# Second mixture's router by two maxima with a tie rule, and its scatters in four runs

### What does this kernel compute?

```python
xn = _layernorm(x, axis=-1)
x = x + _L1_attn_ref(xn, ...) + _L1_ffn_ref(xn, Wg, W11, W12, W2)

def _L1_ffn_ref(x, Wg, W11, W12, W2):          # E, K = 8, 2
    gate_scores = jax.nn.softmax(x @ Wg, axis=-1)
    topk_scores, topk_idx = jax.lax.top_k(gate_scores, K)
    topk_scores = topk_scores / (topk_scores.sum(-1, keepdims=True) + 1e-08)
    gate = jnp.einsum('bsh,ehi->bsei', x, W11)
    value = jnp.einsum('bsh,ehi->bsei', x, W12)
    fused = gate * jax.nn.sigmoid(gate) * value
    expert_out = jnp.einsum('bsei,eih->bseh', fused, W2)
    gathered = jnp.take_along_axis(expert_out, topk_idx[..., None], axis=2)
    out = jnp.sum(topk_scores[..., None] * gathered, axis=2)
```

### What was edited?

The router of the second mixture no longer ranks. It takes the maximum over the experts, marks all that equal it, multiplies the marks by 8 - place (by_place, filled once by eight memsets on GpSimd at the start), takes the maximum again and marks the one that equals it; it subtracts 2 from that probability and does the same once more. The router of the first mixture ranks as before (rank_all). The 32 scatters go in four runs instead of two: 12 in round 2 and 12 in round 3 at the old place (send0), and 4 after the key and query casts that follow each of them (send1).

```diff
+        by_place = sb("by_place", [P, 8])
...
-        POOL1 = steps1("kh1' qh1' kh0 qh0 kl0 kl1' send0")
+        POOL1 = steps1("kh1' qh1' send1 kh0 qh0 kl0 kl1' send0")
...
-        ONCE = {"send": range(MOE_FROM - B, MOE_FROM), "cm": (ROUNDS - 1,)}
+        SENDS = {(("send", 0), 2): range(0, 12), (("send", 1), 3): range(12, 16),
+                 (("send", 0), 3): range(16, 28), (("send", 1), 4): range(28, 32)}
...
+            for e in range(E1):
+                pool.memset(by_place[:, e:e + 1], float(E1 - e)).then_inc(pool_chain, 1)
+                count[0] += 1
...
-            def send(b):
+            def send(some):
 
                 pool.wait_ge(routed, 1)
                 pool.wait_ge(slots_cleared, 48)
-                for t in range(TB * b, TB * (b + 1)):
-                    for k in range(2):
-                        if t:
-                            pool.wait_ge(dispatched[k], 16 * t)
-                        pool.indirect_dma_start(
-                            by_expert[:, :], bass.IndirectOffsetOnAxis(idx[:, t, k:k + 1], 0), XM[:, t, :], None,
-                            bounds_check=SLOTS - 1, oob_is_err=False).then_inc(dispatched[k], 16)
+                for n in some:
+                    t, k = n // 2, n % 2
+                    if t:
+                        pool.wait_ge(dispatched[k], 16 * t)
+                    pool.indirect_dma_start(
+                        by_expert[:, :], bass.IndirectOffsetOnAxis(idx[:, t, k:k + 1], 0), XM[:, t, :], None,
+                        bounds_check=SLOTS - 1, oob_is_err=False).then_inc(dispatched[k], 16)
                 for k in range(2):
-                    pool.wait_ge(dispatched[k], 16 * TB * (b + 1))
+                    pool.wait_ge(dispatched[k], 16 * ((some[-1] + 1) // 2))
...
+            def two_largest(e_, p_, rows):
+
+                left, places = gc[:, 0, :].rearrange("p (t e) -> p t e", e=E1), gc[:, 1, :].rearrange("p (t e) -> p t e", e=E1)
+                earliest = by_place[:, :].unsqueeze(1).broadcast_to([P, NT, E1])
+                values = p_
+                for k in range(2):
+                    link(dve.tensor_reduce(lgx[:, :], values, AX.X, ALU.max))
+                    yield
+                    link(dve.tensor_tensor(places, values, rows(lgx[:, :]), ALU.is_equal))
+                    yield
+                    link(dve.tensor_tensor(places, places, earliest, ALU.mult))
+                    yield
+                    link(dve.tensor_reduce(lgx[:, :], places, AX.X, ALU.max))
+                    yield
+                    picked = (sel[:, :, :], left)[k]
+                    link(dve.tensor_tensor(picked, places, rows(lgx[:, :]), ALU.is_equal))
+                    yield
+                    if k == 0:
+                        link(dve.scalar_tensor_tensor(left, sel[:, :, :], -2.0, p_, ALU.mult, ALU.add))
+                        yield
+                        values = left
+                dve.tensor_tensor(sel[:, :, :], sel[:, :, :], left, ALU.add).then_inc(chosen, 1)
+                dve.wait_ge(chosen, 1)
+                yield
+                link(dve.tensor_tensor(e_, p_, sel[:, :, :], ALU.mult))
+                yield
...
-                cmp = gc[:, 0:n, 0:NT * n].rearrange("p f (t e) -> p f t e", e=n)
-                link(dve.memset(gc[:, 0:n, 0:NT * n], 0.0))
-                yield
-                for f in range(n):
...
-                    if f + 1 < n:
-                        yield
-                link(ins)
-                yield
...
                 if layer:
-                    dve.tensor_scalar(sel[:, :, :], rank[:, :, 0:n], 1.5, None, ALU.is_lt).then_inc(chosen, 1)
-                    yield
-                link(dve.scalar_tensor_tensor(e_, rank[:, :, 0:n], 1.5, p_, ALU.is_lt, ALU.mult))
-                yield
+                    yield from two_largest(e_, p_, rows)
+                else:
+                    rank_all(n, e_, p_)
```

More of the change, by code:

```diff
@@ L520, in rounds @@
                             yield item, r
-                    elif item[0] in ONCE:
-                        if r in ONCE[item[0]]:
+                    elif item[0] == "send":
+                        if (item, r) in SENDS:
+                            yield item, r
+                    elif item[0] == "cm":
+                        if r == ROUNDS - 1:
                             yield item, r
@@ L557, in counts @@
             for item, r in rounds(steps):
-                if item[0] == "gate" or item[0] in ONCE:
+                if item[0] in ("gate", "send", "cm"):
                     continue
@@ L956, in _ @@
                     after(pool, *last)
-                    send(r - ONCE[kind][0])
+                    send(SENDS[item, r])
                     continue
@@ L1556, in _, with rank_all, other @@
             dve.tensor_tensor(X[:, :, :], X[:, :, :], XN[:, :, :], ALU.add).then_inc(x_plus, 1)
+            def rank_all(n, e_, p_):
+                cmp = gc[:, 0:n, 0:NT * n].rearrange("p f (t e) -> p f t e", e=n)
+                link(dve.memset(gc[:, 0:n, 0:NT * n], 0.0))
+                for f in range(n):
+                    def other(k):
+                        return p_[:, :, f:f + 1].broadcast_to([P, NT, k])
+                    if f + 1 < n:
+                        ins = dve.tensor_tensor(cmp[:, f, :, f + 1:n], other(n - 1 - f), p_[:, :, f + 1:n],
+                                                ALU.is_ge)
+                    if f:
+                        ins = dve.tensor_tensor(cmp[:, f, :, 0:f], other(f), p_[:, :, 0:f], ALU.is_gt)
+                link(ins)
+                link(dve.tensor_reduce(rank[:, :, 0:n].rearrange("p t e -> p t e"),
+                                       gc[:, 0:n, 0:NT * n].rearrange("p f (t e) -> p t e f", e=n), AX.X, ALU.add))
+                link(dve.scalar_tensor_tensor(e_, rank[:, :, 0:n], 1.5, p_, ALU.is_lt, ALU.mult))
@@ L1592, in gate @@
                 yield
-                cmp = gc[:, 0:n, 0:NT * n].rearrange("p f (t e) -> p f t e", e=n)
-                link(dve.memset(gc[:, 0:n, 0:NT * n], 0.0))
-                yield
-                for f in range(n):
-                    def other(k):
-                        return p_[:, :, f:f + 1].broadcast_to([P, NT, k])
-                    if f + 1 < n:
[L1601 to L1605, removed]
-                        yield
-                link(ins)
-                yield
-                link(dve.tensor_reduce(rank[:, :, 0:n].rearrange("p t e -> p t e"),
-                                       gc[:, 0:n, 0:NT * n].rearrange("p f (t e) -> p t e f", e=n), AX.X, ALU.add))
-                yield
                 if layer:
-                    dve.tensor_scalar(sel[:, :, :], rank[:, :, 0:n], 1.5, None, ALU.is_lt).then_inc(chosen, 1)
-                    yield
-                link(dve.scalar_tensor_tensor(e_, rank[:, :, 0:n], 1.5, p_, ALU.is_lt, ALU.mult))
-                yield
+                    yield from two_largest(e_, p_, rows)
+                else:
+                    rank_all(n, e_, p_)
                 link(dve.tensor_reduce(lgx[:, :], e_, AX.X, ALU.add))
```

### What did one profiled run look like?

One profiled execution on the slowest core, in us unless ns is written; L12 is line 12 of the kernel. 1 busy time (PEld: TensorE's weight loads), 2 busy tenths in 40 slices (PEclk: granted clock), 3 DMA queues, 4 the chain that ended last, 5 costly groups with the idle time before them and its releaser, 6 DMA issues. The chain is left out here.

```text
span 1424.7 us, 26501 instructions
## 1 busy us (share of the span) xinstructions
PE 1297.9 (91%) x8834; PEld 988.7 (69%) x8834; DVE 1084.0 (76%) x3372; ACT 758.7 (53%) x1647; POOL 344.0 (24%) x456
## 2 busy tenths in 40 slices
PE   4389999999999999979976889799999999999996
PEld 2267777777777777655644667578888888888775
DVE  5988888989898888453247767587777887777766
ACT  3316555555556464534333555466666666666663
POOL 4501111111101001100006165433221233333353
PEclk9589999999999999989998999999999999999999
DMA  2000000000000000010001210202221012220012
GB/s 102 1 1 1 1 1 1 2 1 1 1 1 1 2 1 1 7 40 0 0 0 56 67 42 24 66 1 61 60 61 42 27 53 61 61 60 9 9 35 56
DMA packets 39554, 36.21 MB, mean 25 GB/s; under 512 B 2304, under 2 KB 38144, under 8 KB 39168
## 3 DMA queue, kind: packets, MB, share of 16 engines
q1 hardware_dynamic: 37376, 30.36, 7.1%
q0 software_dynamic: 2048, 4.20, 1.0%
HBM read 26.17 MB, written 8.39 MB: 24 GB/s over the span
## 5 line engine op out<-in xcount | busy, mean ns | idle before, releaser
L1091 ACT ACTIVATE pe_<-PS 128x512 f32<-128x512 f32 (+3 forms) x384 | 175.9, 488 | 138.9 <-PE PS L2074 134.5
L1159 ACT ACTIVATE PN<-PS,NM 128x128 f32<-128x128 f32 (+7 forms) x256 | 189.2, 740 | 84.1 <-DVE NM L1782 52.8
L1782 DVE CUSTOM_DVE_ANT_0 PS<-PS,mask_row 128x128 f32<-128x128 f32 (+7 forms) x256 | 194.0, 765 | 42.8 <-PE PS L2225 39.8
L2232 PE MATMUL PS<-ident,PN 128*128 128x128 f32 x1152 | 178.3, 277 | 12.1 <-DVE pe_ L1790 7.8
L2232 PEld LDWEIGHTS PS<-ident,PN 128*128 128x128 f32 x1152 | 137.1, 142 | 52.2 <-issue 32.5
L2224 PE MATMUL PS<-KA,QA 128*128 128x512 f32 (+3 forms) x384 | 158.3, 413 | 10.9 <-ACT PN L1159 5.6
L2054 PE MATMUL PS<-kta,qta 128*128 128x512 f32 (+3 forms) x384 | 149.0, 414 | 10.7 <-DVE tmqs L1481 6.7
L2074 PE MATMUL PS<-qtb,kta 128*128 128x512 f32 (+3 forms) x384 | 133.0, 385 | 0.9 <-ACT pe_ L1091 0.9
L2225 PE MATMUL PS<-KB,QA 128*128 128x512 f32 (+3 forms) x384 | 128.8, 348 | 0.0
L879 POOL TENSOR_SCALAR_AFFINE_SELECT pe_<-pe_ 128x512 f32<-128x512 f32 x64 | 41.1, 642 | 362.6 <-ACT pe_ L1091 362.6
L972 POOL CAST KA<-RAW 64x512 fp32r<-64x512 f32 x64 | 39.3, 614 | 368.1 <-DVE RAW L1804 341.9
(11 more groups left out here) (298 smaller groups left out, 2926.8 us busy)
## 6 DMA issues: line engine op xcount, KB each, us to landing
W<-w SPq DMA_DIRECT2D x40, 384.0 KB, 4.1
W<-by_expert SPq DMA_DIRECT2D x10, 256.0 KB, 4.9
expert_out<-YS SPq DMA_DIRECT2D x10, 256.0 KB, 2.3
W<-w SPq DMA_DIRECT2D x1, 2508.0 KB, 10.8
by_expert<-WOZ SPq DMA_DIRECT2D x2, 1024.0 KB, 6.8
W<-w SPq DMA_DIRECT2D x1, 1536.0 KB, 5.9
X<-x SPq DMA_DIRECT2D x2, 512.0 KB, 4.8
out<-X SPq DMA_DIRECT2D x2, 512.0 KB, 3.2
```

Of the source, the lines that this page charges most:

```text
L1091: act.activation(pe_[:, h, n % 2, 0:w], PS[:, 4 + h % 2, 0:w], ACT.Exp, scale=HD0 ** -0.5)\
L1159: act.activation(prob_rows(u, r), scores_of(u), ACT.Exp, bias=NM[:, u:u + 1], scale=-1.0, accum_out=SM[:, r % 2, u:u + 1]).then_inc(score_ ...
L1782: dve.tensor_tensor_reduce(scores_of(u), scores_of(u), mask_row[:, S - w:S], -HD1 ** -0.5, -MASKED, ALU.add, ALU.min, NM[:, u:u + 1]).then ...
L2232: ins = pe.transpose(PS[:, ring_bank[item, r], (j - 4 * k) * P:(j - 4 * k + 1) * P], prob_rows(u, r)[:, j * P:(j + 1) * P], ident[:, :])
```

### How fast was the old version?

| | us | share of the span |
|---|---|---|
| median of three runs | 1425.39 | |
| the profiled execution's own time | 1426.45 | |
| its span | 1424.7 | |
| TensorE matmul busy | 1297.9 | 91% |
| VectorE busy | 1084.0 | 76% |
| ScalarE busy | 758.7 | 53% |
| GpSimd busy | 344.0 | 24% |

### What did the forecast say?

The prediction took TensorE to bound the kernel around the change. Its terms, 13 (casts) + 2 (clock) + 5 (router) - 0.5 (memsets) = 19.5 us, gave 1406.0 us, with a range of 1401 to 1413.

### Faster or slower?

Run time went down by 0.7%.

The changed kernel takes 1414.88 us, the median of four runs (1414.01 to 1416.55), beside 1424.94 us of the kernel before. The ratio is 0.993, with a 95% interval of 0.9916 to 0.9945: faster by 0.7%, about 10 us, where 19.5 were forecast. The span of the profiled execution is 1414.0 us for 1424.7.

What follows compares the result with a forecast made beforehand.

Steps and rivals of the forecast that it cites:

- The earlier casts: Second attention, scatter rounds: twelve scatters first start GpSimd's casts some 7 us earlier; 6 to 7 us a round, 13 together.
- The four scatters behind the casts: GpSimd's idle gap before the next key copy: they take 6 to 7 us, may hold next casts about 1 us.
- The clock: TensorE in the two scatter rounds: 2 of the 3.8 us that clock and longer busy time could return.
- The router: Second mixture's router on VectorE: thirteen short steps, about 4 us for 9 or 10; 5 us off TensorE's wait.
- The eight small memsets: GpSimd in the prologue: eight small memsets add perhaps 0.5 us.
- The rival: Both rounds: four scatters delay second-half keys more than earlier casts win, router's wait moves to ScalarE; near 1429 us, chance 0.02.

Runs made afterwards that it cites:

- the router alone: The kernel before with only its second router changed to two maxima, the 32 scatters still in two runs of 16: 1424.34 us, ratio 0.9985.

### Why was the prediction wrong?

The direction was right, and so was the mechanism by which the scatters' order wins time; the router's was not. The gain was forecast twice as large: 19.5 us to 1406.0, with a range from 1401, where 10 were measured (1414.88 beside 1424.94 us) and the range ended at 1413.

**The earlier casts, forecast at 6 to 7 us a round: near.** With twelve scatters in place of sixteen ahead of them, GpSimd's casts began 20.1 us after the first scatter in place of 26.9, and 20.4 in place of 25.8 in the second round, 6.8 and 5.4 us less. TensorE's two waits for the copies to RAW in those rounds, 7.3 and 6.2 us, disappeared (0.9 us on a ScalarE copy was left in the second).

**The four scatters behind the casts, forecast to hold back the next casts "by about 1 us": here it failed, and this is the main cause of the missing gain.** They held them by 2.4 us, in both rounds. Part of that is their length: 7.6 us from the query cast's end at 843.6 to the next key cast at 851.2, the wait of 1.4 us for the last transfer included, where 6 to 7 were forecast. Part is the room: GpSimd had idled there until VectorE's copy to RAW ended, 5.8 us behind the query cast, but 0.76 us of that was this copy's own wait for TensorE, late from its stall. With the stall gone the copy came 5.1 us behind the cast. And the hold was not absorbed anywhere: the subtraction behind those casts came later by as much, and TensorE's product over the second half of the keys, which had waited 0.4 us for that subtraction before, now stood 3.0 and 3.1 us. With those scatters taken out of that gap (12, 12 and 8, all in the old place, one round later for the last) these waits fell to 0.6 us and the kernel took 1407.9 us, ratio 0.9865 against 0.993: 9 us. The waits alone explain 5 of the 9. About 2.6 more go with longer busy time in the round of the second wait, where TensorE was busy 38.0 us at a granted clock of 0.92, and 35.3 at 1.00 without those scatters.

The three rounds that the scatters touch show the same. From one key copy to the next they took 45.6, 44.9 and 37.6 us before and 37.4, 40.0 and 41.8 after: 13.1 us came in the first two, with the clock's return and the first of the new waits in them, and the third, which holds the second of these waits, gave 4.2 back.

**The clock, forecast to return 2 us: in part.** Over 813 to 851 us it rose from 0.95 to 1.00, over 851 to 891 from 0.88 to 1.00, but over 891 to 930 it stayed at 0.91 while the new wait lay in it. TensorE's busy time in the three rounds fell from 37.7, 37.5 and 36.4 us to 34.6, 35.2 and 38.0: 3.8 us less, but 2.1 of them came with the router alone as well, so about 1.7 go with the scatters.

**The router, forecast at 5 us off TensorE's wait for a copy to pe_: 2.1 measured** (the router alone: ratio 0.9985, 0.9975 to 0.9995), and that wait moved by 0.4. The failing step was to add up the rows of the comparisons, 1.0 to 1.3 us each, as their own cost, and to set short steps of 0.2 to 0.3 us against them. Those durations were a wait for GpSimd, whose subtractions read SBUF at that time. The new steps with two inputs in SBUF took 1.08 to 1.28 us in the same place, and TensorE's wait moved from 7.8 to 7.4 us. With the four subtractions turned into memsets of about the same length, the new steps took 0.29 us and the wait 3.9 us; in the kernel before, the comparisons took 0.18 to 0.23 us, the wait 4.7 us, and the kernel 2.9 us less. Counted from the start of the second attention, the copy to pe_ came 1.1 us earlier with the router alone. The rest of what the router saved lies behind that copy, where the reduction over 128x1024 of 1.93 us is gone.

The Trainium skill, SBUF — State Buffer, section "Who interferes with whom", states that VectorE instructions with two SBUF inputs contend with GpSimd instructions that read SBUF and not with those that only write it. The traces agree: 1.17 us beside subtractions, 0.29 us beside memsets. It also holds that tensor_reduce never contends on trn2; that agrees with the 0.28 and 0.29 us of the reductions at 768.7 and 771.6, beside the subtractions.

**The eight small memsets, forecast at 0.5 us:** they took 0.33 us in one row at 1.16, and the last clearing of the prologue began 0.2 us later (8.25 for 8.02), about half of the forecast and too little to matter.

**The rival**, that the four scatters would cost more than the earlier casts win, named the right place. They cost 9 us of the 17 that the scatters without them gave (ratio 0.9865 for 0.9985 with the router alone), so they cost less than the earlier casts won, and the sign held.

Open: how much of those 9 us is the four transfers and how much the 1.4 us wait for the last of them was not tried. The changed kernel with the four subtractions turned into memsets had its copy to pe_ 3 us earlier and ended only 1.4 us earlier, with an interval that reaches zero. Its trace shows half of the 3 us lost on one VectorE step that took 1.70 us in place of 0.17 beside a GpSimd memset. The other half went with a granted clock of 0.67 between 784 and 792 us, read in one profiled execution; why the clock fell there is not shown.

### What carries over to other kernels?

Before work is put into an idle gap, set its whole length, the wait for its last transfer included, against the gap as it will be after the change: the part of the gap that comes from the stall being removed will go too (0.7 of 5.8 us here). Then follow what the gap's owner releases next, down to the engine that bounds: with no slack on that path, 2.4 us too many in GpSimd's gap were 2.6 to 2.7 us more waiting of TensorE in each of two rounds, and about 9 us of the kernel in all. Before a row's duration is booked as the saving, compare it with the same form elsewhere: a step of 0.3 us that shows 1.3 beside a reading GpSimd instruction is waiting, and a cheaper algorithm put in the same place can wait as long.

### What was not expected of the hardware?

- VectorE steps with two inputs in SBUF ended with the end of a GpSimd subtraction, whatever their size: 32 elements 1.25 us and 128 elements 1.28 us, each 0.2 to 0.3 us beside memsets. A following step of the same kind on a few elements passed at once (0.18 us over 32 elements at 769.79 in the kernel before).
- Memsets were not harmless to every step. A VectorE step with one input (TENSOR_SCALAR) ended with a GpSimd memset in both kernels without the subtractions: 1.70 us over 16 elements in place of 0.17, and 0.92 us over 128 elements in place of 0.23.
- A scatter of 128 rows was issued every 1.5 us on average, but once in each run of 12 or 16 GpSimd waited 1.5 to 2.6 us for an earlier one to land (2.63 and 1.62 before, 1.50 and 2.01 after).
- The clock fell behind one short wait and not behind another of the same length. In the changed kernel TensorE waited 3.0 us up to 860.2 and had a granted clock of 1.00 from 861 to 866; it waited 3.1 us up to 900.2 and had 0.50, the lower of its two levels, from 901 to 906. With waits of 0.6 us in both places, in the kernel that took 1407.9 us, it had 1.00 behind both. In the round of the second one TensorE was busy 2.7 us longer, nearly the length of the wait again. What decides between the two cases is not shown.
